# Scores and row maxima share seven PSUM banks, the exponential is taken per head, and the seams are reordered

### What does this kernel compute?

```python
xn = layernorm(x)
# layer 0: linear attention (elu features, 16 heads of 16), gated by u; shared MLP of 1024
# plus a routed MLP of 128 weighted by a top-2 softmax
x = x + L0_attn(xn) + L0_ffn(xn)
xn = layernorm(x)
# layer 1: causal softmax attention over 2048 positions, 16 heads of 16, keys and values from a latent of 64
scores = q @ k.T ; scores[future] = -inf
ctx = softmax(scores / 4) @ v
x = x + (ctx @ W_o.T + b_o) + ternary_ffn(xn)      # 704 hidden columns
```

### What was edited?

- The seven banks other than that of pv are shared from the last up product of the last block on. `share_banks` walks the plan with rough costs of each step and gives each mx, mt, ct, fa, fb, dm one of the banks that it expects free first, and each score pair two. The two banks of a pair no longer lie side by side.
- So the exponential of a pair becomes two instructions of 512 columns, one per head, each with its own semaphore; a score product waits for its own bank alone; pv waits for both halves.
- Of the maxima products handed out in a batch of two score pairs, one goes ahead of the first pair, as before. Ahead of the second pair go half of those left, where it was one; the others follow it.
- First maxima in the last block of stage 2: two after the first gate product, two on either side of each later one, where two followed each gate and each up product.
- The seams: the layer-0 down weights are split on ScalarE and GpSimd in three parts, later; the layer-1 weight splits move ahead of the last down steps, and one pair of them further into stage 2; the last block's queries are staged in a buffer of their own, so ScalarE no longer waits for the store before it; the addition of a bias to x moves.

```diff
-BESIDE = 2
...
-            ("w", 2), ("wh", 3), ("w", 3), ("proj", 1), ("proj", 2), ("ffn", 0, 0), ("ffn", 0, 1), ("proj", 3), ("wh", 4),
-            ("ffn", 0, 2), ("wp", 4), ("wh", 5), ("w", 5), ("ffn", 0, 3), ("xb", 0), ("ffn", 0, 4), ("ls", 1), ("ffn", 0, 5),
-            ("ffn", 0, 6), ("ln", 1), ("xb", 1), ("ffn", 0, 7)]
+            ("w", 2), ("wh", 3), ("w", 3), ("proj", 1), ("proj", 2), ("ffn", 0, 0), ("ffn", 0, 1), ("proj", 3), ("wh", 5), ("w", 5),
+            ("ffn", 0, 2), ("wp", 0), ("ffn", 0, 3), ("ls", 1), ("wp", 1), ("ffn", 0, 4), ("wp", 2), ("ffn", 0, 5), ("ln", 1),
+            ("ffn", 0, 6), ("ffn", 0, 7)]
...
+            plan += [("xb", b)] if b < 2 else []
...
-    plan += [("down", n), ("wo", 0, 0), ("wo", 0, 1), ("ls2", 0), ("w2", 0), ("w2", 1), ("w2s",), ("ln2", 0)]
-    plan += [("down", n + 1), ("w2p", 5), ("w2", 2), ("w2", 3), ("down", n + 2), ("w2", 4), ("xT", 0, 0), ("xT", 0, 1)]
+    plan += [("w2", 0), ("w2", 1), ("w2s",), ("w2", 2), ("w2", 3), ("down", n), ("wo", 0, 0), ("wo", 0, 1), ("ls2", 0)]
+    plan += [("w2", 4), ("ln2", 0), ("down", n + 1), ("w2p", 5), ("down", n + 2), ("xT", 0, 0), ("xT", 0, 1)]
...
-        plan += {0: [("w2d",), ("w2", 6)], 1: [("w2p", 7)]}.get(b, [])
+        plan += [("w2p", 7)] if b == 1 else []
...
+        plan += [("w2d",), ("w2", 6)] if b == 0 else []
...
-                if rows < BESIDE:
-                    take(1)
+                take(1 if rows == 0 else len(units) // 2 if rows == 1 else 0)
                 rows += 1
...
+def share_banks(steps):
+    te = ve = se = 0
+    free, shared = dict.fromkeys(range(1, 8), 0), {}
+    for s in steps:
+        kind = s[0]
+        if kind in ("pv", "dn"):
+            te += 1100 if kind == "dn" else 480 if s[3] % 2 else 700
+            if kind == "dn":
+                ve = max(ve, te + 200) + 400
+                free[shared["dm", *s[1:]][0]] = ve + 200
+            continue
+        if kind not in ("sx", "sxd", "mx", "mt", "ct", "fa", "fb", "dm"):
+            continue
+        shared[s] = tuple(sorted(free, key=lambda i: free[i])[:2 if kind in ("sx", "sxd") else 1])
+        te = max(te, *(free[i] for i in shared[s]))
+        if kind in ("sx", "sxd"):
+            columns = BLK - max(0, s[3] - TPB * s[1]) * P
+            te += columns // 2 + 20
+            for i in shared[s]:
+                se = max(se, te + 200) + columns * 4 // 5 + 80
+                free[i] = se + 200
+        elif kind == "mx":
+            ve = max(ve, te + 400) + reading(s)
+            te += 220 if s[5] else 70
+            free[shared[s][0]] = ve + 200
+        elif kind == "dm":
+            te += 1100
+            free[shared[s][0]] = 1 << 30
+        elif kind == "fb":
+            te += 800
+            ve = max(ve, te + 200) + 400
+            free[shared[s][0]] = ve + 200
+        else:
+            te += 300
+            se = max(se, te + 250) + 300
+            free[shared[s][0]] = se + 200
+    return shared
...
     for s in plan2:
-        plan.append(s)
-        if s[:2] in (("fg", b), ("f1", b)):
-            plan += take(2)
+        if s[:2] == ("fg", b):
+            plan += (take(2) if s[2] else []) + [s] + take(2)
+        else:
+            plan.append(s)
+    plan += take(2)
     for i in range(TPB):
...
-    "sx": [("s_done0", 1), ("s_done1", 1), ("p_exp", 1)],
-    "sxd": [("s_done0", 1), ("s_done1", 1), ("p_exp", 1), ("p_masked", 1)],
+    "sx": [("s_done0", 1), ("s_done1", 1), ("p_exp0", 1), ("p_exp1", 1)],
+    "sxd": [("s_done0", 1), ("s_done1", 1), ("p_exp0", 1), ("p_exp1", 1), ("p_masked", 1)],
...
+        views = [bank[i][:] for i in range(4)] + [gu[i][:, e, :] for i in range(2) for e in range(2)]
+        shared = share_banks(plan[plan.index(("f1", NB - 1, M1 - 1)):])
         banks_of, before_in_bank = {}, {}
         holder, rounds = {}, {2: 0, 3: 0}
         for s in plan:
-            if s[0] in ("T", "qT", "oT", "xT") and s[2] == 0 or s[0] == "down" and s[1] % TPB == 0 or s[0] == "v" and s[2] == 0 and s[1] < NB - 1:
+            if s[0] in ("T", "qT", "oT", "xT") and s[2] == 0 or s[0] == "down" and s[1] % TPB == 0 and s[1] < T // P - TPB or s == ("wo", 0, 1) or s[0] == "v" and s[2] == 0 and s[1] < NB - 1:
                 banks_of[s] = (1,)
             elif s[0] == "proj":
                 banks_of[s] = (2, 3) if s[1] != 1 else ()
-            elif s[0] in ("T", "qT", "oT", "xT", "down", "out", "wo", "v", "d1"):
+            elif s[0] in ("T", "qT", "oT", "xT", "down", "out", "wo", "d1") or s[0] == "v" and s[1] < NB - 1:
                 banks_of[s] = (2 + rounds[2] % 2,)
                 rounds[2] += 1
+            elif s in shared:
+                banks_of[s] = shared[s]
+            elif s[0] == "f1":
+                if s[1] < NB - 1:
+                    continue
+                banks_of[s] = (4, 5) if (s[1] * M1 + s[2]) % 2 == 0 else (6, 7)
             elif s[0] in bank_free:
                 banks_of[s] = (1 + rounds[3] % 3,)
                 rounds[3] += 1
             else:
                 continue
-            before_in_bank[s] = [holder[i] for i in banks_of[s] if i in holder]
-            holder.update({i: s for i in banks_of[s]})
-        def bank_of(step):
-            return bank[banks_of[step][0]]
-        def wait_bank(pe, step):
-            for user in before_in_bank[step]:
-                wait(pe, bank_free[user[0]], ("dn", *user[1:]) if user[0] == "dm" else user)
+            before_in_bank[s] = [holder.get(i) for i in banks_of[s]]
+            holder.update({i: (s, e) for e, i in enumerate(banks_of[s])})
+        def bank_of(step, e=0):
+            return views[banks_of[step][e]]
+        def wait_bank(pe, step, which=slice(None)):
+            for user, e in filter(None, before_in_bank[step][which]):
+                wait(pe, bank_free[user[0]].format(e), ("dn", *user[1:]) if user[0] == "dm" else user)
...
-                    if scores >= 2:
-                        pe.wait_ge(S["p_exp"], scores - 1)
-                    else:
-                        wait(pe, "h2_raw", last("f1"))
                     for e in range(2):
+                        wait_bank(pe, step, slice(e, e + 1))
                         rows = slice(64 * e, 64 * (e + 1))
-                        pe.matmul(gu[scores % 2][:, e, off:], k_stack(j, p)[rows, tiles(kt)], qs[slot][rows, off:],
+                        pe.matmul(bank_of(step, e)[:, off:], k_stack(j, p)[rows, tiles(kt)], qs[slot][rows, off:],
                                   start=True, stop=True).then_inc(S[f"s_done{e}"], 1)
-                    scores += 1
...
-                    elif g + 1 > scores - 2:
-                        wait(pe, "p_exp", own)
+                    else:
+                        wait(pe, "p_exp0", own)
+                        wait(pe, "p_exp1", own)
...
+                    if 2 <= f <= 4:
+                        part = tiles(f - 2, M0 // 3)
+                        act.wait_ge(S[arrived1[4][0]], arrived1[4][1])
+                        act.activation(wdn[:, HI, part], raw1v[4][:, part], ACT.Copy).then_inc(S["wdn_hi"], 1)
...
-                    prev = before(step, ("st",))
-                    if prev:
-                        act.wait_ge(S["staged{}{}".format(*prev[1:])], STAGED)
-                    act.activation(qks[:, HI, hf, :], bank[0][:], ACT.Copy).then_inc(S["col_hi"], 1)
+                    if step[:2] == ("q", NB - 1):
+                        wait(act, "nat_done", ("wo", b, 1))
+                        to = q_last
+                    else:
+                        prev = before(step, ("st",))
+                        if prev == ("st", NB - 1, 0):
+                            prev = ("st", NB - 2, 1)
+                        if prev:
+                            act.wait_ge(S["staged{}{}".format(*prev[1:])], STAGED)
+                        to = qks
+                    act.activation(to[:, HI, hf, :], bank[0][:], ACT.Copy).then_inc(S["col_hi"], 1)
...
-                    wait(act, "s_done0", step)
-                    wait(act, "s_done1", step)
                     if g == 0:
                         wait(act, "nat_free", last("wo"))
                         wait(act, "nat_done", last("wo"))
+                        act.wait_ge(S[f"staged{NB - 1}0"], STAGED)
                     if g >= 4:
                         act.wait_ge(S["pv_done"], g - 3)
-                    act.activation(pr[:, g % 4, :, off:], gu[g % 2][:, :, off:], ACT.Exp, scale=QK_SCALE)\
-                        .then_inc(S["p_exp"], 1)
+                    for e in range(2):
+                        wait(act, f"s_done{e}", step)
+                        act.activation(pr[:, g % 4, e, off:], bank_of(step, e)[:, off:], ACT.Exp, scale=QK_SCALE)\
+                            .then_inc(S[f"p_exp{e}"], 1)
...
-                    i = step[1]
-                    wait(pool, "w_hi", ("wh", i))
-                    pool.tensor_tensor(split1[i][:, LO], raw1v[i], split1[i][:, HI], ALU.subtract).then_inc(S["wp_lo"], 1)
```

(25 more changed lines are left out.)

### Where does the old version spend its time?

How to read it: one execution, slowest core, us unless ns; L and a number is a source line. 1 busy time by engine, 2 the same in 40 slices (tenths; PEclk the granted TensorE clock), 3 DMA queues, 4 the chain that set the end, 5 groups by cost and what they waited for, 6 DMA issues and landing times.

```text
span 866.6 us, 15994 instructions
## 1 busy us (share of the span) xinstructions
PE 803.8 (93%) x5944; PEld 551.3 (64%) x5944; DVE 656.6 (76%) x1576; ACT 423.8 (49%) x624; POOL 231.4 (27%) x284
## 2 busy tenths in 40 slices
PE   4879999999887999988899999999999999999997
PEld 4659898987776888875555545555444555555445
DVE  4766867677567675757589997889899899999733
ACT  4431413332323232313166656666775667777773
POOL 0774745544324342522011111111001000010021
PEclk9999999998989999999999999999999999999999
DMA  9500000003021222732333331344533133201101
GB/s 322 218 0 2 0 2 1 1 1 116 1 75 47 76 74 83 176 116 76 106 75 86 75 73 49 76 101 104 114 89 75 33 79 81 62 25 26 26 2 50
DMA packets 27869, 60.55 MB, mean 70 GB/s; under 512 B 3216, under 2 KB 11920, under 8 KB 26704
## 3 DMA queue, kind: packets, MB, share of 16 engines
q1 hardware_dynamic: 27792, 59.54, 24.7%
HBM read 44.71 MB, written 18.74 MB: 73 GB/s over the span
## 4 chain that ended last, share of the span: by engine, by line
PE 46%; DVE 6%; issue 2%; ACT 1%; DMA 0%; ACTq 0%; DVEq 0%
PE bank L912 16%; PE bank L869 16%; DVE mxp L1323 4%; PE pairB L890 4%; PE pairA L890 3%; PE bank L533 3%; DVE junk L1329 1%; PE bank L921 1%; ACT pr L1059 1%; PE pairB L533 1%; PE pairA L533 1%; PE bank L928 1%; PE bank L875 1%; DVE cx L1356 0%; DVE rden L1350 0%
## 5 line engine op out<-in xcount | busy, mean ns | idle before, releaser
L1323 DVE TENSOR_REDUCE mxp<-bank 128x1 f32<-128x512 f32 x384 | 242.6, 684 | 13.7 <-PE bank L869 12.1
L1059 ACT ACTIVATE pr<-pairA 128x1024 f32<-128x1024 f32 (+1 forms) x160 | 150.3, 939 | 120.4 <-PE pairA L890 96.3
L912 PE MATMUL bank<-pr,vv 128*32 128x256 f32 (+1 forms) x2304 | 164.7, 374 | 0.8 <-ACT cxT L1069 0.6
L1479 POOL TENSOR_SCALAR_AFFINE_SELECT pr<-pr 128x256 f32<-128x256 f32 x128 | 50.7, 408 | 390.2 <-ACT pr L1059 390.2
L1329 DVE CUSTOM_DVE_ANT_0 junk<-bank,cmask 128x128 bf16<-128x128 f32 (+3 forms) x256 | 117.4, 487 | 30.1 <-PE bank L869 28.8
L1059 ACT ACTIVATE pr<-pairB 128x1024 f32<-128x1024 f32 (+2 forms) x160 | 135.7, 848 | 3.1 <-PE pairB L890 3.1
L912 PEld LDWEIGHTS bank<-pr,vv 128*32 128x32 f32 x2304 | 65.9, 109 | 68.7 <-issue 38.0
L869 PE MATMUL bank<-ks,qs_early 63*128 63x512 f32 (+3 forms) x256 | 88.6, 429 | 7.0 <-DVE mxp L1323 3.3
L869 PE MATMUL bank<-ks_late,qs_late 63*128 63x512 f32 (+3 forms) x192 | 68.9, 425 | 2.6 <-DVE mxp L1323 0.7
L869 PEld LDWEIGHTS bank<-ks,qs_early 63*128 63x128 f32 x256 | 41.6, 186 | 45.2 <-DVE mxp L1323 20.8
L869 PE MATMUL bank<-ks_late,qs_early 63*128 63x512 f32 (+3 forms) x192 | 67.2, 415 | 2.3 <-DVE mxp L1323 1.6
(11 more groups left out here) (167 smaller groups left out, 1386.4 us busy)
## 6 DMA issues: line engine op xcount, KB each, us to landing
scr_q<-qks SPq DMA_DIRECT2D x24, 256.0 KB
scr_k<-qks SPq DMA_DIRECT2D x24, 256.0 KB
qs_early<-scr_q SPq DMA_DIRECT2D x44, 126.0 KB
ks_late<-scr_k SPq DMA_DIRECT2D x12, 384.0 KB
ks<-scr_k SPq DMA_DIRECT2D x8, 512.0 KB
ks_late<-scr_k SPq DMA_DIRECT2D x8, 512.0 KB
qs_late<-scr_q SPq DMA_DIRECT2D x20, 126.0 KB
ks<-scr_k SPq DMA_DIRECT2D x8, 256.0 KB
```

The costliest lines, as they stand in the source:

```text
L912: mm = pe.matmul(bank[0][32 * c:32 * c + 32, lo - hf * 2 * P:2 * P], vv[:, kt, 2 * p + e, :], pr[:, g % 4, e, lo:(hf + 1) * 2 * P], start= ...
L1059: act.activation(pr[:, g % 4, :, off:], gu[g % 2][:, :, off:], ACT.Exp, scale=QK_SCALE)\
L1323: dve.tensor_reduce(to, scores[:], AX_X, ALU.max).then_inc(S["mx_red"], 1)
L1479: pool.affine_select(out=square, in_=square, compare_op=ALU.is_ge, fill=0.0, base=0, pattern=[[0, 2], [1, P]], channel_multiplier=-1).then ...
```

### What were the times without the change?

| | before |
|---|---|
| device time, median of 3 (lowest to highest) | 868.76 us (865.01 to 870.88) |
| profiled execution, its own time | 868.29 us |
| its span | 866.6 us |
| TensorE matmul busy | 803.8 us, 93% |
| TensorE weight load busy | 551.3 us, 64% |
| VectorE busy | 656.6 us, 76% |
| ScalarE busy | 423.8 us, 49% |
| GpSimd busy | 231.4 us, 27% |

### What happened to the run time?

Faster: a run takes 2.6% less time than it did.

| | before | after |
|---|---|---|
| device time, median of 4 executions (lowest to highest) | 869.06 us (865.01 to 870.88) | 846.00 us (845.37 to 846.13) |
| ratio after to before, 95% interval | | 0.9739 (0.9705 to 0.9774) |
| profiled execution, its own time | 868.29 us | 846.04 us |
| its span | 866.6 us | 844.3 us |

The change makes the kernel 23 us (2.6%) faster. The traces show where. The table gives the times at which matmuls of some steps start.

The account below looks back on a forecast made before the run. The prediction took the attention to be held by VectorE's reads of the maxima products and TensorE's single queue feeding it. Attention -11, exponential +2 and seams -2 summed to -11 us, giving 858 us, range 846 to 871 us.

Parts of the forecast that it names:

- The 11 us for them: Attention: shared banks and waits for one bank win back a third of some 35 us of VectorE's gaps, 11 us.
- The 2 us charged for the exponential in the last stretch: Attention's last stretch, ScalarE near its limit: two half exponentials take 0.17 us more per pair, 2 us charged.
- may save 2 us of such waits: At the seams: reordered weight splits and freed query staging may save 2 us of TensorE's waits.
- the two waits that had been read: At the seams: TensorE waits 5.6 us for GpSimd's xn and 4.7 us for VectorE's split of turned operands.
- The rival: Attention: a pair's scores fall apart, late second halves delay value products, 13 us more, 880 us; slower by over 1%: 0.14.

### Why was the prediction right in direction and too small?

The main cause of the measured 23 us: in the attention TensorE's queue is held by how soon it finds a free PSUM bank, and putting the banks of scores and maxima into one pool took 859.1 us to 844.9 us with nothing else changed, 14 us. The reordered seams are the other part (the first seam lies between stage 1 and stage 2, near 210 us, the second between stage 2 and the attention, near 430 us): with both reordered and the banks left apart the kernel took 858.6 us where it had taken 868.3 us, 10 us.

Point by point:

- The bound in the attention was named rightly: VectorE's reads of the maxima (684 ns before, 683 ns after for 512 columns), fed by one TensorE queue, with gaps in them that more freely used banks win back. VectorE's work stayed at 655 us; its gaps between 440 and 700 us fell from 27.2 to 20.9 us, and the time from the first value product to the last maxima product from 403.7 to 393.0 us. The 11 us for them, a third of 35 us of idle time, was somewhat too small: 14 us. The third was a guess, so its nearness owes something to luck; and some of the 14 us lies ahead of the attention, where the prediction saw none: from the last transpose before it to the first value product, 57.5 us with the banks apart and 55.4 us with them shared. The trace before could have shown the cause more sharply than VectorE's gaps did: maxima products stood 79.4 us in all for VectorE to clear a bank; after, 37.9 us for VectorE and 18.4 us for ScalarE.
- The 2 us charged for the exponential in the last stretch did not come. It was reckoned from 0.17 us a pair, two of 598 ns for one of 1025 ns. With the exponential split, each score waiting for its own bank, and the banks still apart the kernel took 859.1 us, against 858.6 us; that is the sum of the split's cost and the finer wait's gain, and it is within the intervals. By that step ScalarE's busy time rose by 18.4 us (424.3 to 442.7), which over 320 pairs is 0.058 us each, as two in a row overlap. The view of ScalarE in order of time (start, length) after the change:

```profile
703.81 0.61 ACT L1120 ACTIVATE pr<-bank 128x512 f32<-128x512 f32 x1
704.29 0.62 ACT L1120 ACTIVATE pr<-pairA 128x512 f32<-128x512 f32 x1
```

  The second begins 0.48 us after the first, which lasts 0.61 us, so the pair takes 1.10 us. The Trainium skill, "ScalarE: Activation LUTs", section "What ACT_TABLE_LOAD costs", gives 186 ns and 0.833 ns an element for an instruction with immediate scale and bias, which for 512 elements is an estimate of 613 ns, and says that instructions in a row overlap by about 93 ns; the trace agrees on the length, with 607 ns, and the overlap here is larger, 130 ns. Nor did the last stretch suffer: from the last maxima product to the last value product it took 20.1 us before and after. That stretch was also read wrongly: between 800 and 850 us the maxima were said to be over, but the last maxima product starts at 834.8 us, and VectorE is still busy 26.58 of those 50 us.
- The step that failed is the seams: "may save 2 us of such waits". The seams gave 9.7 us, 4.6 us the first and 5.1 us the second. As a forecast of waits alone the 2 us was close: the two waits that had been read, 10.3 us together, became 3.1 us, but a wait for x_res of up to 5.9 us came in their place, and all of TensorE's waits between 190 and 440 us fell from 24.8 us to 22.0 us with the first seam reordered and 22.5 us with both. What failed is that waits were taken for the whole of a seam's cost. TensorE's granted clock had no term, and the second seam no row, although TensorE was busy only 7.72 and 8.14 of 10 us from 410 to 430 us in the trace before. The clock falls behind TensorE's waits. The same trace shows it from 220 us on, where TensorE was busy 1.17 of 4 us (the seventh number is the mean granted clock, 0.50 being the lower level of 1.2 GHz):

```profile
220.00:224.00 4.00, 1.17 (x7) 1.17 (x8) 2.09 (x4) 3.06 (x6) 1.52 (x2) 0.90 0.02 4
224.00:228.00 4.00, 4.00 (x25) 4.00 (x25) 0.14 (x1) 2.72 (x4) 0.00 (x0) 0.67 0.00 0
228.00:232.00 4.00, 4.00 (x36) 4.00 (x35) 2.69 (x6) 0.00 (x0) 0.00 (x0) 1.00 0.00 0
```

  The Trainium skill, "TensorE: Matmul & The Clock Gate", section "What's actually happening", says that activity releases a throttled clock; these rows agree, as TensorE is busy throughout from 224 us on and the clock is back at 1.00 in the last of them. With the second seam reordered on top of the first, the two stretches of 10 us from 420 to 440 us went from 0.80 and 0.86 to 1.00, and the median of the executions' mean clocks rose from 0.984 to 0.991, which is an estimated 6 us of full clock in 860 us, where 5.1 us were measured. With the first seam alone that median stayed at 0.984, so its 4.6 us are not a higher clock over the kernel; less waiting may be 2.8 us of them (24.8 to 22.0 us in single traces), and where the rest comes from is not shown.
- The rival, that the two scores of a pair would fall apart and make 880 us, did not come: with the exponentials and waits by head alone the time stayed within half a microsecond (858.6 to 859.1 us), and with pairs on any two banks it fell to 844.9 us.
- In sum: attention -11, exponential +2, seams -2 were forecast; -14, 0 (with the finer wait) and -10 were measured, so of the 12 us by which the forecast fell short the seams are nearly 8, and the halved hand-out of maxima gave nothing (844.9 us without it, 846.0 us with it, inside the intervals).

### What carries over to other kernels?

Where one in-order queue of TensorE feeds two readers (here VectorE and ScalarE), count the banks first: look for weight loads that wait for a reader to clear a bank, pool the banks of both readers, and choose each bank by which is expected free first; a plain rotation over the same seven banks took 851.7 us, where the forecast gave 844.9 us and banks kept apart 859.1 us. Before giving a bank to anything else, time the kernel with one bank less; here that cost 45 us.

Read a seam between stages by its waits and by the granted clock of the stretch behind them, and give every seam that the change touches a term of its own.

### What was not expected of the hardware?

- One bank of seven was worth 45 us of 845 (890.4 us with six banks shared), while the kernel with three banks for maxima and four for scores kept apart took 859.1 us. Between 440 and 800 us VectorE waited 37.5 us for maxima products with six banks (11.8 + 8.3 + 6.9 + 5.1 + 3.4 + 2.0), 18.0 us after the change (4.2 + 4.0 + 2.9 + 2.7 + 2.1 + 2.1) and 19.6 us before it (11.6 + 8.0). Why six in common fall behind three and four apart was not tried.
- The granted clock differs between executions of one kernel: nine of the kernel before on one chip had a mean of 0.978 to 0.992. The same stage-1 code came to the last step of its seam (the first transpose of xn for layer 1) at 217.8 us in one trace and at 221.1 us in another, whose mean clocks over the kernel were 0.991 and 0.988. A difference of 3 us between single traces ahead of 250 us is therefore no proof of a change's doing. All the same the means tell kernels apart: they were 0.978 to 0.986 in 20 of 22 executions with the second seam as it was, and 0.987 to 0.994 in 22 of 24 with it reordered. The Trainium skill, "TensorE: Matmul & The Clock Gate", section "What's actually happening", says that the number of matmuls at the low clock varies from run to run of one kernel; the executions agree, with the numbers above.
